# Four graph layers on one core: one kept row tile for both kinds of score, even tiles, row parts on two row groups, and a running maximum across layer changes

### Which function is being tuned?

```python
def _L1_gnn_ref(h, adj, W, a):            # one graph attention layer; layers 0 and 2 differ in details
    Wh = h @ W                            # h: 8192 x 64, adj: 8192 x 8192 of 0 and 1
    a1, a2 = (a[:F_OUT, 0], a[F_OUT:, 0])
    e = (Wh @ a1)[:, None] + (Wh @ a2)[None, :]
    e = jax.nn.leaky_relu(e, negative_slope=ALPHA)
    scores = jnp.where(adj > 0, e, jnp.float32(NEG_INF))
    attention = jax.nn.softmax(scores, axis=1)
    h_prime = attention @ Wh
    return jax.nn.elu(h_prime)

x = _layernorm(x + _L0_gnn_ref(x, L0_gnn_entity_embs, adj, L0_gnn_W, L0_gnn_a), axis=-1)
x = _layernorm(x + _L1_gnn_ref(x, adj, L1_gnn_W, L1_gnn_a), axis=-1)
x = _layernorm(x + _L2_gnn_ref(x, adj, L2_gnn_W, L2_gnn_a), axis=-1)
x = _layernorm(x + _L3_gnn_ref(x, adj, L3_gnn_U), axis=-1)   # relu((adj.T @ x) @ U.T / deg)
```

### What was edited?

- `rows` holds one relu argument row S1 and one shift row R2. VectorE's score was max(R2 - tb, R1); it is now max(S1, nb) + R2, with nb = -tb. ScalarE's relu reads the same S1, so the separate `s_row` tile and its fills are gone.
- Which tiles are by relu: `u % 8 not in (2, 5, 7)`, 40 of 64, in every strip of layers 1 and 2 but the last of layer 2. The row maxima are spread evenly over the 64 tiles, nine tiles ahead.
- The row parts lie on partitions 0 to 8 for one half of the columns and 32 to 40 for the other, and each half's matmul reads only its own row group; before, each read all 128 partitions, mostly zeros.
- At a layer change the work goes on without a stop: the first strip of layers 1 and 2 starts with a shift from its first 56 pieces, its sums are turned out at tile 56, the last 8 tiles use the full maximum, and the early sums are multiplied by the exponential of the difference of the two shifts and added. Node features of the next layer are copied into place by eighths.
- Small pieces of finishing a strip are put at other tiles, the turn and the t row at others too.

The core of the diff:

```diff
-        if L == 2 and s == NS - 1:
-            return u < 3
-        return u < 3 or (u % 3 != 0 and u < 55)
+        return u % 8 not in (2, 5, 7)
...
+    def two_part(S):
+        return S >= NS and S % NS == 0
+
+    def version(S, early=False):
+        L = S // NS
+        return S if L == 0 else S + L - (1 if two_part(S) and early else 0)
+
+    def version_of(k):
+        return version(k // TS, k % TS < SPLIT)
...
-            return [(S + 1, u - LATE)] if L < LAYERS - 1 and 0 <= u - LATE < TS - SB else []
+            if L == LAYERS - 1:
+                return []
+            if u >= TS - AHEAD:
+                return [(S + 2, u - TS + AHEAD)]
+            return [(S + 1, n) for n in range(SPLIT) if 6 + n * 7 // 8 == u]
         if L == 0:
...
-        return [(S + 1, n) for n in range(TS * u // MAX_TILES, min(TS, TS * (u + 1) // MAX_TILES))]
+        if u >= TS - AHEAD:
+            return [(S + 2, u - TS + AHEAD)] if s < NS - 2 else []
+        if s > 0:
+            return [(S + 1, u + AHEAD)]
+        first = [(S + 1, n) for n in range(AHEAD, 53)] + [(S, n) for n in range(SPLIT, TS)]
+        jobs = first + [(S + 1, n) for n in range(53, TS)]
+        return [job for i, job in enumerate(jobs) if i * (TS - AHEAD) // len(jobs) == u]
...
-            def copy_rows(S, which, h):
-                copy_fill((("r1", "r2")[which], S, h), rows[:, S % 2, which, BANK * h:BANK * h + BANK], BANK)
-
-            def copy_s_row(S, h):
-                copy_fill(("srow", S, h), s_row[:, BANK * h:BANK * h + BANK], BANK)
-
-            def copy_parts(S):
-                act.wait_ge(fill_done, fill_no[("parts", S)] + 1)
-                if S < NS:
-                    act.activation(acc_rows[0:part_rows, :], misc_b[0:part_rows, 0:W], ACT.Copy).then_inc(fill_copied, 1)
-                else:
-                    act.wait_ge(rows_zeroed, 1)
-                    act.activation(rows_sb[0:part_rows, :], misc_b[0:part_rows, 0:W], ACT.Copy).then_inc(fill_copied, 1)
+            def copy_s1(S, h):
+                copy_fill(("s1", S, h), rows[:, S % 2, 0, BANK * h:BANK * h + BANK], BANK)
+
+            def copy_r2(v, h):
+                copy_fill(("r2", v, h), rows[:, v % 2, 1, BANK * h:BANK * h + BANK], BANK)
+
+            def copy_parts(v):
+                act.wait_ge(fill_done, fill_no[("parts", v)] + 1)
+                to = rows_sb0 if v < NS else rows_sb[:, v % 2, :]
+                if v == NS:
+                    act.wait_ge(conv_done, SB * CH)
+                act.activation(to[0:64, :], misc_b[0:64, 0:BANK], ACT.Copy)\
+                   .then_inc(fill_copied, 1)
...
+            def rescale(L):
+                act.wait_ge(rescale_in, L)
+                act.activation(e_small[:, 7, :], pr[:, 3, :], ACT.Exp).then_inc(rescale_done, 1)
...
             def relu(k):
                 S, jb, lp = k // TS, k % TS, k // KT % 2
-                act.wait_ge(exp_done, max(KT * (k // KT), k - 2))
+                if k < KT + 2:
+                    act.wait_ge(exp_done, k - 1)
+                elif k == KT + 2:
+                    act.wait_ge(cleared, 2)
+                else:
+                    act.wait_ge(exp_done, k - 2)
+                columns_there(k)
                 if jb < 4:
-                    act.wait_ge(fill_copied, fill_no[("srow", S, 1)] + 1)
-                    act.wait_ge(cols_done, k // KT)
-                    act.wait_ge(cleared, 2)
-                act.activation(z(k), s_row[:, :], ACT.Relu, bias=tb_col[:, lp, jb:jb + 1]).then_inc(relu_score, 1)
+                    act.wait_ge(fill_copied, fill_no[("s1", S, 1)] + 1)
+                act.activation(z(k), rows[:, S % 2, 0, :], ACT.Relu, bias=tb_col[:, lp, jb:jb + 1]).then_inc(relu_score, 1)
 
             def expo(k):
                 jb, lp = k % TS, k // KT % 2
...
-            def rows_maximum(S):
-                dve.wait_ge(max_done, max_no(S, TS - 1))
+            def prepare(S, n):
+                early = n < TS - 1
+                v = version(S, early)
                 L, s = S // NS, S % NS
                 cols = slice(SB * s, SB * s + SB)
-                y, m, sc = pr[:, 0, :], pr[:, 1, :], s_col[:, L % 2, cols]
-                if S > 0:
-                    dve.wait_ge(fill_done, fill_no[("parts", S - 1)] + 1)
-                then(dve.tensor_reduce(row_max[:, :], part_max[:, S % 2, :, :], AX_X, ALU.max))
+                y, sc = pr[:, 0, :], s_col[:, L % 2, cols]
+                m = pr[:, 2, :] if early else pr[:, 1, :]
...
+                if two_part(S) and not early:
+                    dve.tensor_tensor(pr[:, 3, :], pr[:, 2, :], m, ALU.subtract).then_inc(rescale_in, 1)
+                then(dve.scalar_tensor_tensor(out=row_cols[:, 0, :], in0=sc, scalar=SLOPES[L], in1=m, op0=ALU.mult,
+                                              op1=ALU.subtract))
+                split_parts(row_cols[:, :, :], [parts_by[:, i, 0:2, :] for i in range(PARTS)], row_left[:, :, :])\
                     .then_inc(prep_done, 1)
 
...
 
             def score(k):
                 S, jb, lp = k // TS, k % TS, k // KT % 2
-                dve.wait_ge(exp_done, max(KT * (k // KT), k - (1 if k < KT else 2)))
-                if jb < 6:
-                    dve.wait_ge(fill_copied, fill_no[("r2", S, 1)] + 1)
-                    dve.wait_ge(cleared, 1 if k < KT else 2)
-                r1, r2 = rows[:, S % 2, 0, :], rows[:, S % 2, 1, :]
-                dve.scalar_tensor_tensor(out=z(k), in0=r2, scalar=tb_col[:, lp, jb:jb + 1], in1=r1,
-                                         op0=ALU.subtract, op1=ALU.max).then_inc(max_score, 1)
+                v = version_of(k)
+                if k < KT + 2:
+                    dve.wait_ge(exp_done, max(0, k - 1))
+                elif k == KT + 2:
+                    dve.wait_ge(cleared, 2)
+                else:
+                    dve.wait_ge(exp_done, k - 2)
+                if jb < 6 or SPLIT <= jb < SPLIT + 6:
+                    dve.wait_ge(fill_copied, fill_no[("r2", v, 1)] + 1)
+                if k < 6:
+                    dve.wait_ge(cleared, 1)
+                if L_first(k):
+                    dve.wait_ge(cols_done, 2 * (k // KT) - (jb < SPLIT))
+                dve.scalar_tensor_tensor(out=z(k), in0=rows[:, S % 2, 0, :], scalar=nb_col[:, lp, jb:jb + 1],
+                                         in1=rows[:, v % 2, 1, :], op0=ALU.max, op1=ALU.add).then_inc(max_score, 1)
+
+            def L_first(k):
+                return k >= KT and (k % KT < 6 or SPLIT <= k % KT < SPLIT + 6)
 
             def wide(col, w=F):
                 return col.unsqueeze(2).to_broadcast([P, SB, w])
...
+            def rescale_sums(S):
+                dve.wait_ge(fill_copied, fill_no[("early turn", S, 1)] + 1)
+                dve.wait_ge(rescale_done, S // NS)
+                then(dve.tensor_tensor(acc_sb[:, :, :], acc_sb[:, :, :], wide(e_small[:, 7, :], FA), ALU.mult))
+
+            def add_turned(S, h):
+                part = acc_sb[:, SB // 2 * h:SB // 2 * h + SB // 2, :]
+                dve.wait_ge(fill_done, fill_no[("turn", S, h)] + 1)
+                dve.tensor_tensor(part, misc[:, 0:SB // 2 * FA].rearrange("p (b f) -> p b f", b=SB // 2), part, ALU.add)\
+                   .then_inc(fill_copied, 1)
...
             for L in range(LAYERS):
-                if L > 0:
-                    S = NS * L
-                    for i in range(12):
-                        finish_rows(S - 1, i)
-                    dve.wait_ge(st_done, S)
-                    split_t(L, slice(NB - SB, NB))
-                    columns(L, slice(NB - SB, NB)).then_inc(cols_done, 1)
-                    if L == 1:
-                        dve.wait_ge(conv_done, SB * CH)
-                        dve.memset(rows_sb.bitcast(F32), 0.0).then_inc(rows_zeroed, 1)
-                    for n in range(TS - SB, TS):
-                        row_maximum(S, n)
-                    rows_maximum(S)
-                else:
-                    for k in range(LEAD):
-                        score(k)
                 for s in range(NS):
                     S = NS * L + s
                     for u in range(TS):
                         k = TS * S + u
...
+                        for to, n in row_maxima_at(L, s, u):
+                            row_maximum(to, n)
+                            if n == TS - 1 or two_part(to) and n == SPLIT - 1:
+                                prepare(to, n)
+                        if k + LEAD < KT * LAYERS and not by_relu(k + LEAD):
                             score(k + LEAD)
...
-                if S < NS:
-                    held_in, chosen = acc_rows[0:part_rows, half_of], sel[0:part_rows, q, :]
-                else:
-                    held_in, chosen = rows_sb[:, half_of], sel[:, q, :]
-                pe.matmul(misc, chosen, held_in, start=True, stop=True).then_inc(fill_done, 1)
-
-            def row_fill(S, which, h):
-                from_parts((("r1", "r2")[which], S, h), S, 1 - which, h)
-
```

(148 more changed lines are left out.)

326 lines of the change are left out of this document (159 added, 167 removed).

### What did one profiled run look like?

One profiled execution on the slowest core, in us unless ns is written; L12 is line 12 of the kernel. 1 busy time (PEld: TensorE's weight loads), 2 busy tenths in 40 slices (PEclk: granted clock), 3 DMA queues, 4 the chain that ended last, 5 costly groups with the idle time before them and its releaser, 6 DMA issues.

```text
span 3918.6 us, 57290 instructions
## 1 busy us (share of the span) xinstructions
PE 3505.5 (89%) x21890; PEld 1579.5 (40%) x21890; DVE 3467.9 (88%) x5137; ACT 3104.7 (79%) x3152; POOL 185.6 (5%) x133
## 2 busy tenths in 40 slices
PE   4398989989899996999999999969999999999998
PEld 4133333333333332434433443424444444444776
DVE  6799999999999896898889887878988898888887
ACT  5688888888888655888888888948988898886765
POOL 0000000000000000000000000000000000000323
PEclk9699999999999997999999999979999999999998
DMA  9887777877777210111111111101111111212663
GB/s 307 315 278 252 248 255 256 265 241 255 257 259 252 92 54 33 65 65 65 66 65 67 65 66 64 65 33 65 70 71 65 65 65 69 71 67 87 237 229 114
DMA packets 124116, 546.95 MB, mean 140 GB/s; under 512 B 21440, under 2 KB 25536, under 8 KB 91072
## 3 DMA queue, kind: packets, MB, share of 16 engines
q1 hardware_dynamic: 121776, 541.18, 40.7%
q10 hardware_dynamic: 2064, 2.10, 0.3%
HBM read 474.02 MB, written 69.21 MB: 139 GB/s over the span
## 4 chain that ended last, share of the span: by engine, by line
PE 46%; DVE 29%; issue 17%; ACT 5%; DMA 2%; SPq 1%; POOL 0%; ACTq 0%; DVEq 0%; POOLq 0%
PE banks L1102 22%; DVE scrap L707 13%; PE banks L1086 10%; DVE banks L775 10%; PE banks L1198 6%; PE banks L1076 4%; DMA ring<-in_adj 2%; ACT prob L539 1%; ACT banks L531 1%; ACT ring L465 1%; PE banks L1029 1%; PE banks L1066 1%; DVE part_max L707 1%; PE banks L1143 0%; DVE acc_sb L810 0%
## 5 line engine op out<-in xcount | busy, mean ns | idle before, releaser
L1102 PE MATMUL banks<-prob,h_mem 128*64 128x512 f32 (+1 forms) x6144 | 2087.6, 614 | 25.1 <-ACT acc_t L514 15.3
L707 DVE CUSTOM_DVE_ANT_0 scrap<-ring,t_row 128x1024 int8<-128x1024 int8 x1536 | 1826.5, 1219 | 62.9 <-ACT ring L465 26.2
L775 DVE SCALAR_TENSOR_TENSOR banks<-rows,tb_col 128x1024 f32<-128x1024 f32 x978 | 1252.9, 1288 | 271.0 <-ACT prob L539 257.3
L539 ACT ACTIVATE prob<-banks,t_col 128x1024 f32<-128x1024 f32 x978 | 1085.4, 1110 | 344.7 <-PE banks L1086 341.8
L1086 PEld LDWEIGHTS banks<-big_diag,ring 128*128 128x128 fp8e4 x12288 | 753.1, 98 | 981.0 <-DVE banks L775 647.6
L1086 PE MATMUL banks<-big_diag,ring 128*128 128x128 bf16 x12288 | 954.1, 221 | 144.0 <-DVE banks L775 141.6
L539 ACT ACTIVATE prob<-banks,at_col 128x1024 f32<-128x1024 f32 x558 | 618.9, 1112 | 137.3 <-PE banks L1086 136.8
L1102 PEld LDWEIGHTS banks<-prob,h_mem 128*64 128x64 f32 (+1 forms) x6144 | 446.9, 136 | 441.7 <-issue 304.0
L531 ACT ACTIVATE banks<-ring,tb_col 128x1024 f32<-128x1024 f32 x558 | 621.8, 1115 | 0.2
L465 ACT ACTIVATE ring<-ring 128x1024 int8<-128x1024 int32 x512 | 537.0, 1049 | 65.1 <-DMA ring<-in_adj 65.0
L1076 PE MATMUL banks<-ring,sel 128*128 128x512 bf16 x1116 | 341.1, 388 | 0.0
(11 more groups left out here) (169 smaller groups left out, 890.7 us busy)
## 6 DMA issues: line engine op xcount, KB each, us to landing
ring<-in_adj SPq DMA_DIRECT2D x512, 512.0 KB, 4.5
ring<-mask_bytes SPq DMA_DIRECT2D x192, 1024.0 KB, 4.8
mask_bytes<-ring SPq DMA_DIRECT2D x64, 1024.0 KB, 7.6
out_x<-x_cur SPq DMA_DIRECT2D x8, 256.0 KB, 3.7
prob<-in_L_gnn_a SPq DMA_DIRECT2D x6, 0.2 KB, 8.0
prob<-in_L_gnn_W SPq DMA_DIRECT2D x3, 16.0 KB, 7.9
x_cur<-in_x ACTq DMA_DIRECT2D x1, 0.2 KB, 13.5
prob<-in_L_gnn_U SPq DMA_DIRECT2D x1, 16.0 KB, 7.2
```

What stands on the lines that cost most here:

```text
L539: act.activation(prob[:, k % PROBS, :], z(k), ACT.Exp, bias=shift[:, lp, jb:jb + 1]).then_inc(exp_done, 1)
L707: dve.tensor_tensor_reduce(scrap[:, no % 2, :], chunk(g)[:, b, :], t_row[:, W * c:W * c + W], 1.0, -3.0e38, ALU.add, ALU.max, part_max[:, ...
L775: dve.scalar_tensor_tensor(out=z(k), in0=r2, scalar=tb_col[:, lp, jb:jb + 1], in1=r1, op0=ALU.subtract, op1=ALU.max).then_inc(max_score, 1)
L1102: last = pe.matmul(into, held_in, prob[:, k % PROBS, BANK * h:BANK * h + BANK], start=(jb == 0), stop=False, skip_group_check=True)
```

### How fast was the old version?

| what | before |
|---|---|
| time, median of 3 runs | 3922.5 us (3918.82 to 3922.57) |
| the profiled execution's own time | 3920.41 us |
| its span in the trace | 3918.6 us |
| PE busy over the span | 3505.5 us (89%) |
| DVE busy | 3467.9 us (88%) |
| ACT busy | 3104.7 us (79%) |
| shares of the chain that ended last | PE 46%, DVE 29%, issue 17%, ACT 5% |
| layer 0, 900 to 1200 us: PE, DVE, ACT busy | 277.23, 293.83, 248.69 us |
| layer 1, 1600 to 2400 us: PE, DVE, ACT busy | 753.89, 712.61, 687.68 us |
| layer 1, 1600 to 2400 us: granted TensorE clock | 0.99 |

### What happened to the run time?

Run time went down by 4.1%.

The kernel took 3758.4 us (median of 4 runs, 3757.01 to 3760.09) against 3920.66 us for the kernel before in the same comparison: a ratio of 0.9589, 95% interval 0.9572 to 0.9606, so 162 us less. The span of the profiled execution fell from 3918.6 to 3754.9 us.

A forecast was written before the change was run, and what follows sets the result against it. TensorE was taken to set the pace in layers 1 and 2, busy 753.89 of 800 us. From 3922.5 us, 60 for the layer changes and about 120 over 15 strips were subtracted: about 3742 us, range 3680 to 3845.

The forecast's parts named there:

- The layer changes: At the two layer changes: removing the stops, less work taken back by VectorE and early sums, gains 60 us net.
- the first term: At the two layer changes: the stops go, with 69 us of idle TensorE and some slow work.
- The row parts: Relu tiles, layers 1 and 2: overlap on two row groups halves 0.44 us; 0.22 us for 37 tiles, 8 us a strip.
- The even tiles: Strips of layers 1 and 2: dropped fills and the stall ahead of the even last tiles bring 1 or 2 us.
- The sum: Layers 1 and 2: 8 us a strip over 15 strips, about 120 us, beside 60 us from the layer changes.
- even flow without overlap: Relu tiles' row parts don't overlap but work flows evenly: still 3840 us.
- The way to a slower end: Row parts don't overlap, VectorE is late for the mask: 8 us a strip, 120 us over 15 strips, ending at 3980 us.

### Why was the prediction right, and where a step of it was not?

The time was forecast at 3742 us, 3680 to 3845; it came out at 3758.4. The direction and the two places of the gain were right. The sizes were not: the row parts and the layer changes brought less than forecast and the even tiles more. That the sum comes within 17 us is in part luck.

**The main cause.** Some 104 of the 162 us come from the twelve steady strips of layers 1 and 2, where TensorE sets the pace: 49.6 us less busy time (about 10 of it a higher granted clock) and 54.8 us less idle time. Two changes make them, and experiments show both. With the two row parts of a relu tile in one row group, one after the other, the kernel took 3841.2 us, 83 more, with TensorE idle for 7 us in twelve strips. With the old distribution of row maxima and relu tiles it took 3861.3 us, 103 more, with TensorE idle for 101 us in them instead of 25. With both undone it took 3880.6 us. The other 56 us come from the stretches around the two layer changes.

**The layer changes: forecast 60 us.** The argument was that 69 us of idle TensorE and some slow work go, about 75 us in all, and that about 15 us come back, 10 of them in layer 0's last strip, where VectorE does the same work inside tiles. The nearest run to the layer change alone is the one with row parts and distribution both undone. In it the four stretches around the layer changes took 43.5 us less than before: those that had held the stops were 77.2 us shorter, and the first strips of layers 1 and 2 were 33.7 us longer (151.9 and 145.9 us, where they had been 131.9 and 132.2). Up to 7 us of that is this run's longer row part, an estimate from 0.10 us for 74 relu tiles. So the first term was right and what comes back was put too low, some 30 us instead of 15, and it comes back in the first strips and not in layer 0's last: VectorE is busy 132.19 and 129.93 us in them instead of 111.33.

**The row parts: forecast halved, 0.44 to 0.22 us; measured 0.32. This is the step that failed.** The reason given, that matmuls on separate row groups overlap as those on separate column groups do, holds: two together span 0.39 us where one lasts 0.38. The term was mis-sized because it counted the row parts alone and not the mask's weight load behind them. In the kernel before, that load ran under the second row part, 0.21 us ahead of its matmul; behind row parts that use only some rows of the array it starts only with its matmul, which leaves 0.1 us open in each relu tile. A run with both row parts in one group of 64 rows, overlap gone but that wait kept, put the pair at 0.54 us. The Trainium skill has the rule in TensorEngine Tiling, Key Properties: changing the tiling mode, unlike changing only the tile, drains TensorE. The trace agrees, with a price of about 0.1 us for one change. The Trainium skill also has, in TensorE: Matmul & The Clock Gate, The mechanism, a line that a weight load overlaps matmuls in flight only where the row group differs; the trace of the kernel before doesn't agree with that line, since full-array weight loads of the mask start 0.21 us ahead of their matmul, under a full-array row part, and the measurement decides. It agrees with the sentence ahead of it in the same section, by which a load into the background weight buffer goes ahead as well. So the row parts brought 0.12 us for 37 tiles, 4.4 us a strip, where 8 were forecast: TensorE's busy time fell by 49.6 us over twelve strips, 4.1 a strip, the higher clock, the dropped fills and three more relu tiles included.

**The even tiles: forecast 1 or 2 us a strip with the dropped fills, measured 4.6.** The step took VectorE and ScalarE as not overtaking TensorE by much, and so gave the spreading nearly no value. In the kernel before TensorE idled for 6.7 us a strip, now for 2.1. Packing only the row maxima into the first 54 tiles again cost 108 us; putting back only the relu tiles, 37 instead of 40 and at their old places, cost 72, and the place and the number were not told apart. Without the new distribution the row groups brought 19 us instead of 83. With the maxima packed, the chain of waits ran along VectorE from maximum to maximum. A sum of per-engine totals can't show that: there VectorE was busy for 1329.7 of 1531.9 us, 87%, and TensorE idle for 106.3.

**The sum: 8 us a strip for 15 strips.** Twelve of them gave 8.7 each, 104 us for 96. The other three lie in the stretches around the layer changes, which took 597.6 us, 12.3 less than with row parts and distribution undone, where 24 were forecast. There the row groups bring next to nothing: with the row parts in one group these stretches took 599.7 us. So of the 180 us forecast (60, 24 and 96) the spans show 163.7: 43.5, 12.3 and 104.4, and 3.5 elsewhere.

**The side cases.** For even flow without overlap 3840 us was forecast, and the kernel with the row parts in one group took 3841.2. That match is luck: its pair took 0.54 us, and the case had 0.44 in mind. If the 83 us shrink as the added time of a pair does, from 0.22 to 0.12 us, such a kernel would stand near 3804 us, an estimate that no run tested. The way to a slower end, with VectorE late for the mask, did not come about, as each tile got about one maximum; the 108 us of the packed maxima are what such lateness costs.

### What carries over to other kernels?

Where one engine is busy 95% of a stretch and another 89%, cut the work of the first and level the second tile by tile in the same change: here, against the kernel with both undone, they were worth 19 and 39 us alone and 122 together. Price a split of the array into row groups from the start of the pair to the first matmul behind it, not from the pair alone, because here the next full-array weight load no longer hid. A stop at a stage boundary can be removed with a running maximum, but its work comes back in the next strips, so put those strips' lengths into the sum: here some 30 of 77 us came back.

### What did the runs show of the hardware?

Two matmuls of 3 rows by 512 columns on two row groups (partitions 0 and 32), into two PSUM banks, span 0.39 us, one of them 0.38; the same work in one group of 64 rows, or over the full array, spans 0.60. After a pair on part of the rows, overlapped or not, the first full-array weight load starts only with the matmul that needs it, 0.32 and 0.53 us after the pair's start; after full-array row parts it starts 0.21 us ahead of its matmul.

A row maximum on VectorE has a duration of 1.22 us, but in a row of them the next starts 1.15 us later, as this stretch in order of time of the kernel before shows; a count of maxima times that duration makes VectorE look about 6% busier than it is.

```profile
1877.38 1.22 DVE L707 CUSTOM_DVE_ANT_0 scrap<-ring,t_row 128x1024 int8<-128x1024 int8 x1
...
1878.52 1.22 DVE L707 CUSTOM_DVE_ANT_0 scrap<-ring,t_row 128x1024 int8<-128x1024 int8 x1
...
1879.67 1.28 DVE L775 SCALAR_TENSOR_TENSOR banks<-rows,tb_col 128x1024 f32<-128x1024 f32 x1
```
